# Attention with sinks as one loop of 16 tiles, and the last batch of an 8-expert layer handed to GpSimd

### Which function is being tuned?

```python
def _L0_ffn_ref(x, gate_w, w1, b1, w2, b2, gamma, beta):          # 8 experts, top 2
    xn = (x - mu) * jax.lax.rsqrt(var + LN_EPS) * gamma + beta
    probs = jax.nn.softmax(jnp.einsum('bld,de->ble', xn, gate_w), axis=-1)
    w, idx = jax.lax.top_k(probs, TOP_K)
...
    return output + residual

def _L2_attn_ref(x, Wq, Wk, Wv, Wo, head_scales, head_dirs):
    N_HEADS = 8
    N_KV_HEADS = 4
    HEAD_DIM = D_MODEL // N_HEADS
    WINDOW = 128
    SINKS = 4
...
    cos, sin = _rope_tables(T)
    q = _apply_rope(q, cos, sin)
    k = _apply_rope(k, cos, sin)
...
    scores = scores + head_scales[None, :, None, None] * (qp[..., :, None] * kp[..., None, :])
...
    allowed = (j <= i) & ((j < SINKS) | (j >= i - WINDOW + 1))
    scores = jnp.where(allowed[None, None, :, :], scores, -jnp.inf)
    attn = jax.nn.softmax(scores, axis=-1)
    out = jnp.einsum('bhts,bhsd->bhtd', attn, v)
    return out.transpose(0, 2, 1, 3).reshape(B, T, C) @ Wo

x = x + 0.5 * _L0_ffn_ref(...); x = x + _L0_attn_ref(...); x = x + 0.5 * _L0_ffn_ref(...)
x = x + 0.5 * _L1_ffn_ref(...); x = x + _L1_attn_ref(...); x = x + 0.5 * _L1_ffn_ref(...)
x = x + 0.5 * _L2_ffn_ref(...); x = x + _L2_attn_ref(...); x = x + 0.5 * _L2_ffn_ref(...)
```

### Which lines change?

There are four edits. The attention with sinks runs one loop of 16 tiles over both batches: only chunk 0 is projected ahead of the loop, and the projections, rotations and copies of chunks 1 to 3 are spread over seven slots each between the steps, all through one PSUM bank. Its scores use 32-row tiles of the PE array: the query is kept in 2 copies masked by the parity of the head, in place of 8 masked by head. The second 8-expert layer and the first routed layer form one unit: the gather of the last batch and its addition to x are done by GpSimd, while the routed layer begins with batch 0; the barrier of the parts now stands behind that routed layer. The routed layers take chunk 2 up later. In both 8-expert layers the router handles batch 0 through to its slot positions before it normalises batch 1.

```diff
+        for b in range(BATCH - self.hand_over):
+            self.gather(pool, b)
+    def gather(self, pool, b):
+        K, nc = self.K, self.K.nc
+        pool.wait_ge(self.stored[b], 16 * len(M_STORES))
+        for t in range(M_TILES):
+            for k in range(2):
+                nc.gpsimd.indirect_dma_start(K.m_pairs[:, b, k, t, :], None, K.d_out[b],
+                                             bass.IndirectOffsetOnAxis(K.m_pos[:, b, k, t:t + 1], 0)).then_inc(self.gathered[b], 16)
+    def take_over(self, pool, chain, summed):
+        K, S, nc = self.K, self.S, self.K.nc
+        b = BATCH - 1
+        self.gather(pool, b)
+        pool.wait_ge(self.gathered[b], 16 * 2 * M_TILES)
+        pool.wait_ge(S.bias_added, CHUNKS)
+        for half in range(2):
+            x = K.x_chunk(2 * b + half)
+            at = slice(half * CT, (half + 1) * CT)
+            for k in range(2):
+                pairs = K.m_pairs[:, b, k, at, :]
+                chain(nc.gpsimd.tensor_tensor(pairs, pairs, spread(K.m_w[:, b, k, at], D), ALU.mult))
+            for k in range(2):
+                chain.settle()
+                i = nc.gpsimd.tensor_tensor(x, x, K.m_pairs[:, b, k, at, :].rearrange("p t d -> p (t d)"), ALU.add)
+                if k:
+                    i.then_inc(summed, 1)
+                else:
+                    chain(i)
...
-        for c in range(CHUNKS):
-            logits(c)
         pe.wait_ge(S.masks_ready, 1)
         for b in range(BATCH):
+            transposes(2 * b)
+            transposes(2 * b + 1)
+            logits(2 * b)
+            logits(2 * b + 1)
             ranks(b)
...
-        normalise(1)
         residual(0)
         route(0)
+        place(0)
+        normalise(1)
         residual(1)
-        place(0)
         route(1)
         place(1)
...
+        if not self.hand_over:
+            for t in range(M_TILES):
+                combine(1, t)
+            ch.settle()
...
-R_ORDER = ([(0, 0), (1, 0)] + [(0, j) for j in range(1, UNITS)] + [(2, 0)] + [(1, j) for j in range(1, UNITS)] + [(3, 0)]
-           + [(2, j) for j in range(1, UNITS)] + [(3, j) for j in range(1, UNITS)])
+R_ORDER = ([(0, 0), (1, 0)] + [(0, j) for j in range(1, UNITS)] + [(1, j) for j in range(1, 6)] + [(2, 0)]
+           + [(1, j) for j in range(6, UNITS)] + [(3, 0)] + [(2, j) for j in range(1, UNITS)] + [(3, j) for j in range(1, UNITS)])
 R_LAST = [R_ORDER.index((c, UNITS - 1)) for c in range(CHUNKS)]
...
+            if self.moe and c == CHUNKS // 2:
+                self.moe.take_over(pool, chain, S.summed)
             pool.wait_ge(S.var_ready, c + 1)
             nc.gpsimd.tensor_tensor(K.r_rstd[:, c], K.r_var[:, c], K.half[:, :], ALU.pow).then_inc(S.rstd_ready, 1)
+        K.pool_steps = chain.base + chain.steps
...
+            if self.moe and c >= 2:
+                dve.wait_ge(S.summed, c - 1)
...
-            if n == 2:
+            if n == 9:
                 stats(2)
-            if n == 3:
+            if n == 11:
                 normalise(2)
-            if n == 9:
+            if n == 12:
                 stats(3)
-            if n == 11:
+            if n == 13:
                 normalise(3)
...
+    TURNS = "x q q_swapped k k_swapped fold value".split()
+    FIRST_TURN = {1: (0, 0), 2: (3, 0), 3: (7, 0)}
+    STATS_AT, NORM_AT = {1: 2, 5: 3}, {2: 2, 6: 3}
     def __init__(self, K, name):
         self.K, self.S = K, semaphores(K.sem, name, self.SEMS)
+        self.probs_ready = (self.S.probs_ready_0, self.S.probs_ready_1)
+        self.turns = {}
+        for c, (step, slot) in self.FIRST_TURN.items():
+            for n, turn in enumerate(self.TURNS):
+                self.turns[step + (slot + n) // 3, (slot + n) % 3] = (c, turn)
...
-        K.s_head_query = K.scratch(S_H * SEQ).rearrange("p (h t) -> p h t", h=S_H)
+        K.s_head_query = K.scratch(2 * TOKENS).rearrange("p (n t) -> p n t", n=2)
...
+        def turn(c, name):
+            b, j = c // 2, c % 2
+            bank = K.bank[6] if c else K.bank[(6, 0, 1, 2, 3, 4, 5)[self.TURNS.index(name)]]
+            if name == "x":
+                pe.wait_ge(S.normed_ready, c + 1)
+                if c >= 2:
+                    pe.wait_ge(S.value_copied, c)
+                elif c:
+                    pe.wait_ge(S.normed_T_ready, c)
+                for t in range(CT):
+                    m = nc.tensor.transpose(bank[:, t * P:(t + 1) * P], K.xn[:, t * P:(t + 1) * P], K.w.ident)
+                m.then_inc(S.normed_T_done, 1)
...
+            else:
+                n = self.TURNS.index(name) - 1
+                pe.wait_ge(S.normed_T_ready, c + 1)
+                if c and n:
+                    pe.wait_ge(S.rope_read, 4 * c + n)
+                w = (K.w.s_q, K.w.s_q_swapped, K.w.s_k, K.w.s_k_swapped)[n]
+                nc.tensor.matmul(bank, w, K.xnT[:, :], start=True, stop=True).then_inc(S.proj_done, 1)
+        def slot(u, n):
+            if (u, n) in self.turns:
+                turn(*self.turns[u, n])
...
+        def scores(u):
...
+            for q in range(2):
+                for g in (2 * q, 2 * q + 1):
+                    if u:
+                        pe.wait_ge(S.scores_read, S_PAIRS * (u - 1) + g + 1)
+                for n in range(2):
+                    for g in (2 * q, 2 * q + 1):
+                        row = slice(32 * g, 32 * g + 32)
+                        m = nc.tensor.matmul(K.bank[g][:, n * S_WIN:(n + 1) * S_WIN], K.s_head_query[row, n, u * P:(u + 1) * P],
+                                             K.s_folded[row, b, i * P:i * P + S_WIN], start=True, stop=True, tile_position=(32 * g, 0))
+                        if n:
+                            m.then_inc(S.scores_done, 1)
...
-        def body(b):
-            for j in range(2):
-                project(b, j)
-                fold(2 * b + j)
...
-            scores(b, 0)
-            scores(b, 1)
-            for i in range(S_TILES):
-                transposes(b, i)
-                if i:
-                    output(b, i - 1)
-                if i + 2 < S_TILES:
-                    scores(b, i + 2)
-                for q in range(2):
-                    values(b, i, q)
-            output(b, S_TILES - 1)
-        loop(pe, BATCH, body)
+        for name in self.TURNS:
+            turn(0, name)
+        sink_values(0)
+        scores(0)
+        sink_scores(0)
+        scores(1)
+        sink_scores(1)
+        for u in range(TILES):
+            transposes(u)
+            slot(u, 0)
+            if u == S_TILES - 3:
+                sink_values(1)
+            if u:
+                output(u - 1)
+            if u + 2 < TILES:
+                sink_scores(u + 2)
+                scores(u + 2)
+            slot(u, 1)
+            for q in range(2):
+                values(u, q)
+            slot(u, 2)
+        output(TILES - 1)
...
+        def rotate(c, name):
+            n = self.TURNS.index(name) - 1
+            bank = K.bank[6] if c else K.bank[n]
+            at = slice(c % 2 * CHUNK, (c % 2 + 1) * CHUNK)
+            dve.wait_ge(S.proj_done, 4 * c + n + 1)
+            if c or n >= 2:
+                dve.wait_ge(S.key_ready if n < 2 else S.query_ready, c if n < 2 else c + 1)
+            if n % 2 == 0:
+                tt(K.s_cos, bank, K.w.s_cos[:, at], ALU.mult).then_inc(S.rope_read, 1)
+                return
+            tt(K.s_sin, bank, K.w.s_sin[:, at], ALU.mult).then_inc(S.rope_read, 1)
+            dve.wait_ge(S.rope_read, 4 * c + n + 1)
+            if n == 1:
+                tt(K.s_query[:, c * CHUNK:(c + 1) * CHUNK], K.s_cos, K.s_sin, ALU.add).then_inc(S.query_ready, 1)
+            else:
+                if c:
+                    dve.wait_ge(S.fold_done, c)
+                tt(K.s_key, K.s_cos, K.s_sin, ALU.add).then_inc(S.key_ready, 1)
...
+        for u in range(TILES):
+            normalised(u, 0)
+            slot(u - 1, 2)
+            normalised(u, 1)
+            if u in self.NORM_AT:
+                normalise(self.NORM_AT[u])
+            if u + 1 < TILES:
+                masked(u + 1, 0)
+            slot(u, 0)
+            if u == S_TILES - 3:
+                sink_operands(1)
+            if u:
+                update(u - 1)
+            if u + 2 < TILES:
+                sinks(u + 2)
+            if u + 1 < TILES:
+                masked(u + 1, 1)
+            slot(u, 1)
+            if u in self.STATS_AT:
+                stats(self.STATS_AT[u])
...
+def listed(made):
+    return made if isinstance(made, list) else [made]
+def moe_routed(K, moe, routed):
+    moe = Moe(K, moe, hand_over=True)
+    return [moe, Routed(K, routed, moe)]
...
-    (lambda K: Moe(K, "moe1"), lambda K: Window(K, "window"), lambda K: Moe(K, "moe2")),
-    (lambda K: Routed(K, "routed1"), lambda K: Linear(K, "linear"), lambda K: Routed(K, "routed2")),
+    (lambda K: Moe(K, "moe1"), lambda K: Window(K, "window"), lambda K: moe_routed(K, "moe2", "routed1")),
+    (lambda K: Linear(K, "linear"), lambda K: Routed(K, "routed2")),
...
```

(207 more changed lines are left out.)

288 lines of the change are left out of this document (90 added, 198 removed).

### Where does the old version spend its time?

One profiled execution on the slowest core, in us unless ns is written; L12 is line 12 of the kernel. 1 busy time (PEld: TensorE's weight loads), 2 busy tenths in 40 slices (PEclk: granted clock), 3 DMA queues, 4 the chain that ended last, 5 costly groups with the idle time before them and its releaser, 6 DMA issues. The chain is left out here.

```text
span 2027.4 us, 28668 instructions
## 1 busy us (share of the span) xinstructions
PE 1591.5 (79%) x9467; PEld 1023.0 (50%) x9467; DVE 1222.5 (60%) x2708; ACT 903.3 (45%) x2036; POOL 326.1 (16%) x359
## 2 busy tenths in 40 slices
PE   3893899999589299679666785866674989999967
PEld 3893588887489166346444563644441222222224
DVE  5243455554624366866695683869457777878713
ACT  1571244443157032523232462653321767878852
POOL 3433000000343300000022000012120122222220
PEclk9996999999589599889877897977685998999978
DMA  9321000000031100000000000000004131110000
GB/s 356 103 63 30 0 2 1 1 1 1 13 111 53 30 1 1 1 0 1 1 0 1 1 1 1 0 0 0 0 16 125 41 79 41 41 41 2 2 1 21
DMA packets 47131, 60.00 MB, mean 30 GB/s; under 512 B 4688, under 2 KB 41616, under 8 KB 44688
## 3 DMA queue, kind: packets, MB, share of 16 engines
q1 hardware_dynamic: 42896, 49.87, 8.3%
q0 software_dynamic: 4096, 8.40, 1.4%
HBM read 34.33 MB, written 17.63 MB: 26 GB/s over the span
## 5 line engine op out<-in xcount | busy, mean ns | idle before, releaser
L2857 DVE TENSOR_REDUCE scratch<-psum 128x1 f32<-128x1024 f32 x256 | 300.6, 1219 | 82.6 <-PE psum L2680 82.6
L2817 ACT ACTIVATE scratch<-psum 128x512 f32<-128x512 f32 x512 | 273.0, 600 | 65.9 <-PE psum L2708 64.9
L2708 PE MATMUL psum<-w_moe,scratch 75*128 75x512 bf16 x512 | 164.1, 393 | 12.6 <-DMA w_moe<-dense_max 8.9
L2721 PE MATMUL psum<-scratch 128*32 128x512 f32 x1024 | 139.0, 615 | 0.7 <-ACT scratch L2817 0.7
L2708 PEld LDWEIGHTS psum<-w_moe,scratch 75*128 75x128 bf16 x512 | 39.8, 97 | 184.7 <-ACT scratch L2817 128.2
L420 ACT ACTIVATE scratch<-psum,w_moe 128x128 f32<-128x128 f32 x368 | 105.1, 368 | 42.6 <-PE psum L347 42.4
L850 ACT ACTIVATE scratch<-psum 128x512 f32<-128x512 f32 (+1 forms) x88 | 50.6, 595 | 136.4 <-PE psum L756 83.2
L2679 PE MATMUL psum<-scratch,w_moe 64*128 64x512 bf16 x256 | 91.6, 412 | 23.7 <-DVE scratch L2857 13.0
L1009 DVE COPY scratch<-psum 128x512 f32<-128x512 f32 x64 | 44.0, 687 | 104.6 <-PE psum L736 104.4
L347 PE MATMUL psum<-scratch 128*128 128x128 f32 x736 | 102.7, 285 | 2.5 <-DVE scratch L567 1.6
L1222 ACT ACTIVATE scratch<-psum 128x512 f32<-128x512 f32 x72 | 43.0, 597 | 133.4 <-PE psum L1156 133.3
(11 more groups left out here) (357 smaller groups left out, 3334.4 us busy)
## 6 DMA issues: line engine op xcount, KB each, us to landing
moe_out<-scratch SPq DMA_DIRECT2D x8, 512.0 KB, 3.7
dense_parts<-scratch SPq DMA_DIRECT2D x8, 384.0 KB, 3.6
w_moe<-dense_parts SPq DMA_DIRECT2D x16, 192.0 KB
scratch<-dense_parts SPq DMA_DIRECT2D x16, 192.0 KB
moe_slots<-residual SPq DMA_DIRECT2D x2, 1472.0 KB, 15.3
w_window<-in_window SPq DMA_DIRECT2D x1, 2372.5 KB, 14.3
w_routed<-in_routed SPq DMA_DIRECT2D x1, 2248.0 KB, 18.6
w_moe<-in_moe SPq DMA_DIRECT2D x1, 2133.0 KB, 9.2
```

The costliest lines, as they stand in the source:

```text
L2708: nc.tensor.matmul(K.bank[4 + e % 3], K.e_key[rows, n, h, kt * P:(kt + 1) * P], K.e_query[rows, n, h, half * CHUNK:(half + 1) * CHUNK], st ...
L2721: m = nc.tensor.matmul(K.bank[7][32 * h:32 * h + 32, :], K.e_quad[:, q % 2, kt, h, :], K.e_prob[:, g % 2, h, :], start=(kt == 0), stop=(kt ...
L2817: nc.scalar.activation(K.e_prob[:, g % 2, h, :], K.bank[4 + (QUAD * g + h) % 3], ACT.Exp, scale=E_D ** -0.5)\
L2857: nc.vector.tensor_reduce(K.e_max[:, w % 2, column:column + 1], K.psum[:, 2 * (at % 2) * CHUNK:2 * (at % 2 + 1) * CHUNK], AXX, ALU.max, ne ...
```

### How fast was the old version?

| | before |
|---|---|
| median of 3 runs | 2025.23 us (2022.73 to 2029.87) |
| profiled execution | 2029.2 us |
| its span | 2027.4 us |
| mean granted TensorE clock | 0.873 |
| PE busy | 1591.5 us (79%) |
| DVE busy | 1222.5 us (60%) |
| ACT busy | 903.3 us (45%) |
| POOL busy | 326.1 us (16%) |

### What happened to the run time?

Run time stayed within half a per cent, up by 0.41%.

The changed kernel takes 2035.2 us against 2027.4 us before (medians of 8 runs each); the ratio is 1.0041, with a 95% interval of 1.0032 to 1.0050. It is slower by 8 us, where 75 us less was forecast.

The account below looks back on a forecast made before the run. The prediction kept the old sinks step of 9.7 us, with VectorE as the bound, lengthened by VectorE's inserted work. Gains of 30 us at the hand-over and 43 us in the sinks attention, 73 against 2025.2, gave 1952 us (1925 to 1985).

Parts of the forecast that it names:

- the hand-over: Second 8-expert layer to first routed layer: GpSimd gathers and adds behind batch 0; 33.6 us less, 30 us net.
- the barrier's 3.8 us: Barrier of the parts at the start of the routed layer: its 3.8 us return behind that layer.
- The re-ordered router: Routers of both 8-expert layers, taking batch 0 through first: nothing counted for it.
- The ends of the sinks loop: Sinks attention, between batches and ahead of the first step: about 48 us and an estimated 16 us less.
- the dip between the batches: Sinks attention, two stretches with few matmuls plus the dip's ends: about 48 us lost there, all of it goes.
- the way to the first step: Start of the sinks attention: one chunk instead of two projected ahead of the first step, an estimated 16 us less.
- the length of a step: Sinks loop: a step of 75 matmuls lasts 9.7 us, before VectorE's added work lengthens the steps.
- the whole allowance: Sinks steps: VectorE's rotations and about 3 us of normalisation for each of three chunks give back 21 us.
- The strongest other way: Sinks steps wait on three engines in a row, clock 0.66, about 15 us each: about 2037 us; slower had chance 0.04.
- the inserted turns: Sinks loop: work inserted between steps through one PSUM bank, feared to make every step of the 16 wait.

### Why was the prediction wrong?

The forecast was 1952 us (1925 to 1985), as a sum of 30 us gained at the hand-over and 43 us in the sinks attention. The kernel took 2035.2 us, 0.4% more than before.

**The hand-over was right.** It was said that letting the routed layer start while GpSimd gathers and adds the last batch saves 33.6 us, and that the barrier's 3.8 us come back behind the routed layer. From the last slot of the second 8-expert layer to the first activation of the routed experts it is 14.0 us where it was 48.0, so 34.0 us less. GpSimd's sums were ready 35.2 us after the last slot, where about 30 was said, and VectorE took them up without a wait. The lead of the changed kernel fell by 2.3 us from that activation to the start of the second routed layer, a stretch that holds the moved barrier. With the old sinks attention put back into the changed kernel it took 1990.0 us, 2.0% less than before. The re-ordered router was counted as nothing. The last slot ended 7.1 us earlier in the two main profiles, but two profiles with the old router differ by 4.3 us there, and over all eight the gain is anything from 0.5 to 7.2 us.

**The ends of the sinks loop were about right.** It was said that the dip between the batches (48 us) goes and the way to the first step shortens by 16. The first exponential stands 21.8 us after the end of the stage before, and stood 43.0 us after it, 21.2 us less. In the old loop the four intervals between updates of x around the batch boundary took 87.9 us where four steps take 38.2, so 50 us were lost there; that is gone.

**The step that failed is the length of a step.** The prediction took 9.7 us a tile over into the new loop, with VectorE as its bound, and added VectorE's inserted work on top. Without any inserted work a step took 14.6 us (four of them, 1278.7 to 1337.2 us) against 9.54 measured before. Over the 13 intervals between updates that make up the loop that is 66 us, for which the sum had nothing. Steps with inserted work add to it: the nine intervals from 1115.6 to 1278.7 us take 163.1 us, 31 more than nine steps of 14.6, and 15 us more lie between the first exponential and the first update, so 47 us where 21 was the whole allowance. Inside the loop VectorE stood idle 29 us in front of its rotations, until TensorE's projections were there. With the 21 and 50 us gained at the start and between the batches, these terms (66 + 47 - 21 - 50) add up to the 42.6 us, within rounding, by which the stage grew (from 251.7 to 294.3), in place of shrinking by 43.

**Main cause: the new loop ties VectorE's second masking to a chain through VectorE, ScalarE and TensorE, once per tile.** VectorE adds a tile's output to x and takes the next sink scores before it masks the second four heads. The new kernel's output matmuls wait for ScalarE's copy of the sink probabilities, which shares their PSUM bank and stands behind exponentials that VectorE has only just released; the next sink scores wait for the update of x. The old kernel updated x before the second masking as well, but its output followed the transposes at once, and no VectorE idle time stood in front of the update in a steady step. In the new one it is 4.1 to 4.6 us, 62.2 us in all, and VectorE's busy share of steady steps fell from 87% (17.46 of 20 us) to 46 and 62% (9.19 and 12.30 of 20). Moving the second masking ahead of the update, one call, and nothing else, took the kernel to 1999.1 us, 1.6% less than the kernel before, and the stage from 294.3 to 260.0 us. Moving TensorE's scores ahead of its output too took the kernel to 1980.2 us, 2.5% less than before, and the stage to 240.5 us.

**The strongest other way was half right.** The prediction named it: inserted turns make the step wait on three engines in a row, the clock falls to 0.66, a step takes 15 us and the kernel about 2037 us. The time, the step and the clock (0.62) all came out so, and slower had been given 4 in 100. A wait on engines in a row is what the trace shows. But it was put down to the inserted turns and to the clock: steps without any inserted turn are 14.6 us long, and the clock is not what made them so. With all 128 rows of the array in the scores the granted clock over the loop was 0.83 in place of 0.62 and the kernel took 2036.5 us, the same as with row tiles. TensorE's work on the chain is only the output and the sink scores, 0.7 to 1.2 and 0.6 us of 14.6. That its 2037 us met the measured time is therefore in part luck.

In two 20 us stretches of steps without inserted work the granted clock was 0.51 and 0.66, where a steady stretch before had 1.00; TensorE paused 2.3 to 2.9 us before its output in each of these steps. With all rows in the scores and pauses of 2.3 to 3.2 us the same stretches had 0.82 and 0.91, so a good part of the fall comes with the row tiles. The Trainium skill, in TensorE: Matmul & The Clock Gate, section HAM oscillation — how this bites in real kernels, has TensorE's clock fall where bursts of matmuls are parted by waits, as a cost paid again in each round. The trace agrees on a fall beside such pauses; in this loop, where another engine ends the wait, the cost does not show in the time.

**What was missed in the diff.** The waits that sum up to the chain are there to be read: the output of a tile waits for ScalarE's copy of the sink probabilities of the next tile, the sink scores for the update of x that VectorE makes in the same step, and VectorE's masking of the second half stands behind both. The waits in TensorE's part of the changed kernel:

```python
        def sink_scores(u):
...
            if u >= 3:
                pe.wait_ge(S.out_used, u - 2)
...
        def output(u):
            pe.wait_ge(S.value_sum_copied, u + 1)
            if u + 1 < TILES:
                pe.wait_ge(S.sinks_T_copied, u + 2)
```

`out_used` is counted up by VectorE's update of x, `sinks_T_copied` by ScalarE's copy. The rows of busy time say how full an engine is in the old order; they bound the new step from below (VectorE's 17.46 of 20 us at 9.54 us a step: 8.3 us) and do not give it.

**What stays open.** With both orders moved the stage takes 240.5 us, 11 less than before and not 43, and the kernel is only some 10 us faster than with the old sinks attention put back (1980.2 against 1990.0 us). A step still takes 11.1 us against 9.54; which of the remaining waits (update and sink scores through one bank, 1.4 to 2.1 us in front of the update) accounts for it was not tried, as separate banks for them would need one of the eight that are all in use. No run left out inserted work either, so which part of its 47 us the 29 us of waits before the rotations account for is not shown. About 3 us of the 8 lie behind the sinks attention; the stretch from its end to the end of the program differs by up to 4.7 us among the eight profiles (675.8 to 680.5 us), so nothing is read into them.

### What carries over to other kernels?

When a loop is rewritten, price a step by walking its in-order engines round once with the new waits, not by the busy time of the fullest engine in the old loop; a wait that ends on an engine's queue entry behind other work is the link to look for. When VectorE or ScalarE shows several microseconds idle before the same line in every step, ask which ready work stands behind that line in the same queue, and move it ahead. A fallen TensorE clock beside a longer step need not be its cause: raise the clock by itself and see whether the time moves.

### What did the runs show of the hardware?

- Scores in 32-row tiles lowered TensorE's granted clock in an otherwise unchanged loop, from 1.00 to 0.83 in the same stretch, with TensorE busy 17.80 in place of 18.35 us of 20; the stage grew by 5.9 us. Going back to all rows in the changed kernel raised it from 0.62 to 0.83. I had expected the clock to follow the pauses alone.
- Row tiles in different PSUM banks, issued in turn, do overlap: at a granted clock of 1.00, 16 score matmuls took 1.16 us in pairs of row groups taken in turn (first line below, changed kernel ahead of its loop), and 3.83 us over all rows (last line, kernel before), while one matmul is no faster (374 against 379 ns at the least). With the two matmuls of a row group one behind the other, in the kernel before with row tiles alone, they took 2.89 us at the same clock (middle line). The Trainium skill, in TensorE: Matmul & The Clock Gate, section Part 3: Packing small matmuls — row/col tiling, says that tiles of different row groups run at the same time; the trace agrees, by a factor of 3.3 with the tiles taken in pairs. Inside the changed loop little of it is left: at a clock of 0.50 to 0.55 the 16 took 3.72 us.

```profile
1077.05 1.16 PE L2129 MATMUL psum<-scratch 32*128 32x256 f32 x16
...
1175.28 2.89 PE L2032 MATMUL psum<-scratch 32*128 32x256 f32 x16
...
1187.97 3.83 PE L2031 MATMUL psum<-scratch 128*128 128x256 f32 x16
```

- GpSimd's scaling and adding of a batch beside the routed layer took 9.4 us (four multiplications of 1.0 and four additions of 1.3 us each) and did not lengthen VectorE's 0.69 us operations in those microseconds.
